# First and third MoE of a four-layer block: gelus issued during the routing into a ring of 16, small work moved to GpSimd

### Which function is being tuned?

```python
logits = tokens @ router_w.T
probs = softmax(logits)
rw, re = top_k(probs, 2)
rw = rw / maximum(rw.sum(-1, keepdims=True), 1e-12)
combine = zeros((N, E)).at[arange(N)[:, None], re].set(rw)
out = tokens
for e in range(E):
    h = gelu(tokens @ w1[e] + b1[e])
    y = h @ w2[e] + b2[e]
    out = out + combine[:, e:e + 1] * y
```

### What was edited?

The gelus of the 16 units of a first or third MoE go to a ring of 16 slots (`deep`), so no slot is used twice; ScalarE starts them without the copy of the gates and takes that copy after its fifth gelu. TensorE issues units 4 to 7 before the transposes of the gates and units 8 and 9 behind them, in place of 6 warm-up matmuls; in the loop it runs 10 units ahead, and spreads one unit at a time instead of two. The gating multiply writes over the gelu's slot. The skip additions and the preparations (32 operations, each waited for) go from VectorE to GpSimd. The steps of the next norm between the multiplies are 4 a unit instead of 3.

```diff
+        AHEAD = 10
+        deep = kvx_mem[:, 0:16 * 512].rearrange("p (a c) -> p a c", a=16)
...
@@ GpSimd
+            def add_skips(m):
+
+                for c in range(chunks):
+                    t = slice(4 * c, 4 * c + 4)
+                    pool.wait_ge(S["src_ready"], chunks * SPL.index(f"ln{2 * m + 1}") + chunks)
+                    nc.gpsimd.tensor_tensor(res[:, t, :], res[:, t, :], xn[:, t, :], ALU.add)\
+                        .then_inc(S["skip_added"], 1)
+
+            def mix_weights():
...
+            def projection_weights():
+
+                done(nc.gpsimd.tensor_tensor(projs[:, :], K["projw"], K["lng"].broadcast_to([P, 64]), ALU.mult))
+                for name, a in (("mix", mix[:, :]), ("projs", projs[:, :])):
+                    done(nc.gpsimd.tensor_scalar(a, a, WSCALE, 1.0, ALU.mult, ALU.mult))
+                    done(nc.gpsimd.tensor_copy(WH[name], a))
+                    nc.gpsimd.tensor_tensor(WL[name], a, WH[name], ALU.subtract).then_inc(S["mix_set"], 1)
...
+            def done(ins):
+
+                prepared[0] += 1
+                ins.then_inc(S["prepared"], 1)
+                pool.wait_ge(S["prepared"], prepared[0])
+
+            add_skips(0)
             pool.wait_ge(S["b2_ready"], 1)
             scale_weights(["convw", "cbT"])
             weight_lows(["convw", "cbT"])
+            mix_weights()
+            projection_weights()
+            pool.wait_ge(S["consts_set"], 6)
+            last_bias()
+            phi_sums()
 
             pool.wait_ge(S["kv1_out"], 1)
...
             nc.gpsimd.tensor_tensor(cb2, K["cbT"], K["cbT"], ALU.mult).then_inc(S["cb_sq"], 1)
+
+            add_skips(2)
@@ ScalarE
-                if m in SPREAD:
-                    act.wait_ge(S["comb_T"], 2 * SPREAD.index(m) + 1)
-                    nc.scalar.activation(cT[0:2 * E, 0:1024], bank[4][0:2 * E, :].bitcast(fp16), ACT.Copy)\
-                        .then_inc(S["comb_act"], 1)
...
                         act.wait_ge(S["h_out"], n + 1)
-                        if n >= DEPTH:
-                            act.wait_ge(S["second_out"], n - DEPTH + 1)
-                        nc.scalar.activation(g[:, n % DEPTH, :], bank[k % 4][:, :], ACT.Gelu,
+                        nc.scalar.activation(deep[:, k, :], bank[k % 4][:, :], ACT.Gelu,
                                              bias=K[f"b1_{m}"][:, k % units[m]:k % units[m] + 1],
                                              scale=1 / WSCALE).then_inc(S["act_out"], 1)
-                        if k >= 7 and k % units[m] == 3:
-                            copy_out(m, k // units[m] - 1)
+                        if k == 4:
+                            act.wait_ge(S["comb_T"], 2 * SPREAD.index(m) + 1)
+                            nc.scalar.activation(cT[0:2 * E, 0:1024], bank[4][0:2 * E, :].bitcast(fp16), ACT.Copy)\
+                                .then_inc(S["comb_act"], 1)
+                        if k == 13:
+                            copy_out(m, 0)
+                    copy_out(m, 1)
+                    copy_out(m, 2)
@@ VectorE
-                    V.tensor_tensor(gw[:, n % DEPTH, :], g[:, n % DEPTH, :], bank[4 + k % 2][:, :], ALU.mult)\
+                    V.tensor_tensor(deep[:, k, :], deep[:, k, :], bank[4 + k % 2][:, :], ALU.mult)\
                         .then_inc(S["weighted"], 1)
-                    if k == 1:
-                        add_skip(0)
...
-                    if m == 0 and k == 4:
-                        mix_weights()
-                    if m == 0 and k == 6:
-                        projection_weights()
-                    if m == 0 and k == 8:
-                        last_bias()
-                    if m == 0 and k == 9:
-                        phi_sums()
...
                     if k > 12:
-                        for step in range(3 * k - 31, 3 * k - 28):
+                        for step in range(4 * k - 44, 4 * k - 40):
                             early_norm(step)
-                for step in range(17, 20 if m == 0 else 24):
-                    early_norm(step)
                 residual(2)
@@ TensorE
                 if m in SPREAD:
+                    for k in range(early_units, 8):
+                        first(k)
                     for j in range(2):
                         pe.wait_ge(S["comb_ready"], 2 * SPREAD.index(m) + j + 1)
...
-                    keep_warm(6)
+                    for k in range(8, AHEAD):
+                        first(k)
...
-                    for k in range(0, N + 2, 2):
-                        if early_units <= k + 2 < N:
-                            first(k + 2)
-                            first(k + 3)
+                    for k in range(N + 2):
                         if k < N:
                             spread(k)
-                            spread(k + 1)
-                        if k >= 6 and k % U == 2:
+                        if k + AHEAD < N:
+                            first(k + AHEAD)
+                        if k >= 7 and k % U == 3:
                             turn_back(k // U - 1)
-                        if m == 0 and k == N - 2:
+                        if k >= 2:
+                            turned_second(k - 2)
+                        if m == 0 and k == 13:
                             residual_transposed(0, 0)
```

More of the change, by code:

```diff
@@ L167, in metaformer @@
         projs = sb("projs", [P, 64])
+        mix_sums = sb("mix_sums", [P, 64])
         pbias = sb("pbias", [P, 64])
@@ L232, in metaformer @@
             "vec_step src_ready high_ready low_ready halves_T chan_act chan_vec weight_scaled weight_high weight_low_pool weight_low_vec weight_low_act low_difference "
-            "consts_set ones_set negid_set mask4_set center_set centred wc_in x_T x_chan wq_centred wq_in res_T res_chan qkv_out qkv_in sq_ready qk_normed q_T q_chan kv_out kv_sq "
+            "prepared consts_set ones_set negid_set mask4_set center_set centred wc_in x_T x_chan wq_centred wq_in res_T res_chan qkv_out qkv_in sq_ready qk_normed q_T q_chan kv_out kv_sq "
             "norm_begun kvn_out heads_ready gate_out gmax_ready gexp_ready gated wf_in wf_out "
@@ L372, in plain_lows @@
                                                 ALU.subtract).then_inc(S["unit_low_pool"], 1)
+            def add_skips(m):
[5 more added lines that the diff above has]
+            def mix_weights():
+                groups = mix[:, :].rearrange("p (t c) -> p t c", c=16)
+                pool.wait_ge(loaded["l1"], 16)
+                done(nc.gpsimd.tensor_tensor(groups, K["fcmask"].rearrange("p (t c) -> p t c", c=16),
+                                             K["fcrep"].unsqueeze(2).broadcast_to([P, 4, 16]), ALU.mult))
+                for h in range(2):
+                    q = slice(64 * h, 64 * h + 64)
+                    done(nc.gpsimd.tensor_tensor(mix[q, :], mix[q, :], K["ident"][q, 64 * h:64 * h + 64], ALU.add))
+                sums = mix_sums[:, 0:4]
+                for a in (mix[:, :], K["fcb"]):
+                    columns = a.rearrange("p (t c) -> p t c", c=16)
+                    done(nc.gpsimd.tensor_tensor(mix_sums[:, 0:32].rearrange("p (t c) -> p t c", c=8),
+                                                 columns[:, :, 0:8], columns[:, :, 8:16], ALU.add))
+                    for n in (4, 2, 1):
+                        halves = mix_sums[:, 0:32].rearrange("p (t c) -> p t c", c=8)
+                        done(nc.gpsimd.tensor_tensor(halves[:, :, 0:n], halves[:, :, 0:n], halves[:, :, n:2 * n],
+                                                     ALU.add))
+                    done(nc.gpsimd.tensor_scalar(mix_sums[:, 32:64].rearrange("p (t c) -> p t c", c=8)[:, :, 0:1],
+                                                 halves[:, :, 0:1], -1 / 16, 1.0, ALU.mult, ALU.mult))
+                    done(nc.gpsimd.tensor_tensor(
+                        columns, columns, mix_sums[:, 32:64:8].unsqueeze(2).broadcast_to([P, 4, 16]), ALU.add))
@@ new lines, in projection_weights, with last_bias @@
+            def projection_weights():
[4 more added lines that the diff above has]
+                    nc.gpsimd.tensor_tensor(WL[name], a, WH[name], ALU.subtract).then_inc(S["mix_set"], 1)
+            def last_bias():
+                done(nc.gpsimd.tensor_scalar(b2low[:, 0:64], K["b2_3"], WSCALE, 1.0, ALU.mult, ALU.mult))
+                done(nc.gpsimd.tensor_scalar(b2low[:, 64:65], K["headmask"][0:16, 0:1], -1.0, 1.0, ALU.add, ALU.mult))
+                done(nc.gpsimd.tensor_copy(b2both[0:16, :], b2low[:, 0:64]))
+                done(nc.gpsimd.tensor_tensor(b2both[0:16, :], b2both[0:16, :],
+                                             b2low[:, 64:65].broadcast_to([16, 64]), ALU.mult))
+                nc.gpsimd.tensor_tensor(b2both[0:16, :], b2both[0:16, :], b2low[:, 0:64], ALU.add)\
+                    .then_inc(S["b2_both"], 1)
@@ new lines, in phi_sums @@
+            def phi_sums():
+                pool.wait_ge(loaded["l2"], 16)
```

(65 more changed lines are left out.)

### Where does the old version spend its time?

One profiled execution on the slowest core, in us unless ns is written; L12 is line 12 of the kernel. 1 busy time (PEld: TensorE's weight loads), 2 busy tenths in 40 slices (PEclk: granted clock), 3 DMA queues, 4 the chain that ended last, 5 costly groups with the idle time before them and its releaser, 6 DMA issues.

```text
span 440.8 us, 8998 instructions
## 1 busy us (share of the span) xinstructions
PE 356.3 (81%) x3356; PEld 204.3 (46%) x3356; DVE 375.1 (85%) x1287; ACT 212.7 (48%) x396; POOL 118.7 (27%) x126
## 2 busy tenths in 40 slices
PE   7879988869987477999999988903699597089994
PEld 3347443435775333666666655601344231046663
DVE  3987788899997688799999997788866978788997
ACT  2483455224103224888887764400355343039993
POOL 4000020100000000888888770000000017404442
PEclk9998999989999688999999999965799885589998
DMA  8900000000000000000000000000000001000000
GB/s 325 405 8 1 0 3 0 4 1 1 0 0 1 1 0 1 1 3 4 1 1 3 2 2 1 2 0 0 1 1 0 2 3 26 20 1 1 14 15 24
DMA packets 2938, 9.73 MB, mean 22 GB/s; under 512 B 592, under 2 KB 1232, under 8 KB 2768
## 3 DMA queue, kind: packets, MB, share of 16 engines
q1 hardware_dynamic: 1376, 5.23, 3.1%
q10 hardware_dynamic: 1008, 3.42, 1.9%
q0 software_dynamic: 512, 0.53, 0.5%
HBM read 8.63 MB, written 0.52 MB: 21 GB/s over the span
## 4 chain that ended last, share of the span: by engine, by line
PE 30%; DVE 22%; issue 4%; ACT 2%; POOL 1%; DMA 1%; DVEq 0%; ACTq 0%
PE bank L1481 8%; PE bank L1482 7%; PE bank L1512 6%; DVE both L964 6%; PE bank L1418 2%; DVE hx L1348 2%; DVE rs L1326 2%; PE bank L1878 2%; PE bank L1876 2%; DVE rs L1346 2%; POOL kvx_mem L389 1%; PE bank L1538 1%; DVE bst L677 1%; DVE xn L700 1%; DVE xn L702 1%
## 5 line engine op out<-in xcount | busy, mean ns | idle before, releaser
L361 POOL TENSOR_TENSOR kvx_mem<-kvx_mem 128x512 f16<-128x512 f32 x64 | 74.2, 1163 | 100.1 <-ACT kvx_mem L496 100.1
L1418 PE MATMUL bank<-xs 128*128 128x512 f16 x185 | 52.1, 442 | 37.1 <-DVE bst L677 35.7
L1512 PE MATMUL bank<-w_high,kvx_mem 128*128 128x64 f16 x768 | 60.0, 193 | 4.5 <-POOL kvx_mem L361 1.8
L1512 PEld LDWEIGHTS bank<-w_high,kvx_mem 128*128 128x128 f16 x768 | 52.6, 98 | 16.6 <-POOL kvx_mem L371 3.4
L1512 PE MATMUL bank<-w_low,kvx_mem 128*128 128x64 f16 x768 | 59.8, 193 | 0.0
L1481 PE MATMUL bank<-xs,w_high 128*128 128x512 f16 x128 | 50.1, 391 | 3.3 <-DVE kvx_mem L1018 2.7
L1512 PEld LDWEIGHTS bank<-w_low,kvx_mem 128*128 128x128 f16 x768 | 49.2, 98 | 7.3
L1418 PEld LDWEIGHTS bank<-xs 128*128 128x128 f16 x185 | 19.9, 111 | 66.1 <-DVE bst L677 37.4
L1482 PE MATMUL bank<-xs,w_low 128*128 128x512 f16 x128 | 50.0, 391 | 0.0
L1018 DVE SCALAR_TENSOR_TENSOR kvx_mem<-kvx_mem,bank 128x512 f32<-128x512 f32 x64 | 43.6, 683 | 4.9 <-ACT kvx_mem L491 3.9
L491 ACT ACTIVATE kvx_mem<-bank 128x512 f32<-128x512 f32 x64 | 38.1, 596 | 19.0 <-PE bank L1482 18.9
(11 more groups left out here) (359 smaller groups left out, 746.8 us busy)
## 6 DMA issues: line engine op xcount, KB each, us to landing
kvx_mem<-in_m SPq DMA_DIRECT2D x1, 2560.0 KB, 13.7
pack_l<-in_l ACTq DMA_DIRECT2D x1, 898.5 KB, 18.7
kvx_mem<-in_m SPq DMA_DIRECT2D x1, 768.0 KB, 18.6
pack_c<-in_c ACTq DMA_DIRECT2D x1, 648.0 KB, 5.8
pack_l<-in_l SPq DMA_DIRECT2D x1, 586.5 KB, 15.5
pack_x<-in_x SPq DMA_DIRECT2D x1, 512.0 KB, 5.5
pack_half<-in_half ACTq DMA_DIRECT2D x1, 512.0 KB, 7.8
pack_c<-in_c ACTq DMA_DIRECT2D x1, 512.0 KB, 14.1
```

The source lines that it names most:

```text
L361: nc.gpsimd.tensor_tensor(gl[:, n % DEPTH, :], gw[:, n % DEPTH, :], gh[:, n % DEPTH, :], ALU.subtract).then_inc(S["unit_low_pool"], 1)
L1418: T.matmul(bank[unused][:, :], xs[:, 0:P], xs[:, 0:512], start=True, stop=True)
L1512: mm = T.matmul(out_bank[:, at + 64 * t:at + 64 * t + 64], part[:, n % DEPTH, P * t:P * t + P], w[f"w2_{m}"][:, 64 * un:64 * un + 64], sta ...
```

### How fast was the old version?

| what | value |
|---|---|
| time, median of 3 runs | 442.5 us (441.62 to 444.39) |
| span of the profiled execution | 440.8 us |
| VectorE (DVE) busy | 375.1 us, 85% |
| TensorE (PE) busy | 356.3 us, 81% |
| ScalarE (ACT) busy | 212.7 us, 48% |
| GpSimd (POOL) busy | 118.7 us, 27% |
| gelu of a unit, ScalarE, line 468 | x32, mean 676 ns |
| gating multiply of a unit, VectorE, line 898 | x32, mean 681 ns |

### What was expected?

VectorE and TensorE by turns were taken to bound both changed MoE stages. Gains of 4 us in the first and 2.3 in the third sum to 6.3, so 436.2 us, range 432.5 to 441.5.

### Faster or slower?

The kernel now needs 0.89% more time.

The changed kernel took 445.98 us (median of 20 runs, 443.73 to 449.44) against 442.39 us (median of 20, 440.52 to 444.61): a ratio of 1.0089, with a 95% interval from 1.0067 to 1.0112. It is slower, by 3.6 us in the medians. The profiled execution has a span of 445.1 us against 440.8 before.

The account below looks back on a forecast made before the run.

Parts of the forecast that it names:

- The additions were counted as removed from VectorE: First and third MoE, VectorE: the skip additions go away, 4 x 0.33 us a stage.
- The memsets were said to begin after the projections anyway: GpSimd: its 32 small operations end near 78 us, and the attention's memsets begin only after the projections.
- The loop was to take 17 us: TensorE's loop, both stages: 18.2 us less 2.6 us, with 1.3 us of waits, 17 us against 22.9 and 20.7.
- The loop was to begin 0.7 and 2 us later: Ahead of the loop: it begins 0.7 us later in the first MoE, 2 us later in the third.
- The gain of the stages: First MoE gains 5 us, its serial tail leaves 4; third gains 1.7 plus 0.6 for the norm's steps, 2.3.
- The rival: GpSimd's 32 operations cost 1.16 us each, delaying the attention's memsets to 104 us: about 447.5 us; slower by over 1%, 0.07.

Follow-up runs that it names:

- both collisions away: The changed kernel with skip additions waiting for the end of the routing and padding memsets for the third projection: 438.49 us, ratio 0.9898 to the kernel before.

### Why was the prediction wrong?

The main cause of the slower kernel is that the skip additions, given to GpSimd, ran at the same time as VectorE's four subtractions that close the norm, and held them: 3.59 us instead of 1.43 in the first MoE, 3.02 instead of 1.43 in the third, both on the path to the routing. With the additions alone moved behind the routing, the kernel took 440.47 us where the kernel before took 440.94, a ratio of 0.9988 instead of 1.0089.

The prediction was 436.2 us, faster by 6.3; measured were 445.98 against 442.39. Step by step:

- **The additions were counted as removed from VectorE, at no cost elsewhere.** This is the step that failed. They took 1.3 us a stage on VectorE, between multiplies; on GpSimd they started the moment the norm's output was there, when VectorE had its most urgent work with two inputs from SBUF. The prediction asked only what GpSimd's operations cost and when they end, not what VectorE does meanwhile. In the first MoE the loss grew: TensorE idled in gaps of 0.3 to 0.5 us, its granted clock over 55 to 64 us fell to 0.81 of full speed (partly at 1.2 GHz) where it had been 1.00, and the warm-up ahead of the gates' transposes took 3.65 us instead of 2.75. The three traces with this collision show that clock and the five without it don't; the gaps were not made in any other way, so that they are what lowered the clock is not shown by itself. The Trainium skill (SBUF — State Buffer, Who interferes with whom) says that "A DVE instruction with two SBUF inputs contends with a GpSimd instruction that reads SBUF"; by that sentence, which the trace here bears out with 3.59 against 1.43 us, the collision was to be foreseen.
- **The memsets were said to begin after the projections anyway.** That they waited for no preparation was right: GpSimd's list ended at 76.6 us, where 78 was predicted (0.08 us for each wait, where 0.1 was taken without a row). But the norm's small steps now lay at the same time, and one scaling of 128x8 numbers took 2.26 us instead of 0.17, held by seven memsets of 2.21 us. With the memsets moved behind the third projection alone the kernel took 443.32 us, ratio 1.0050, and the first MoE ended 2.1 us earlier. The same section of the Trainium skill says that `tensor_scalar` can take the port pair shared with GpSimd; the trace agrees, and the small operations with two inputs that ran during the same memsets before the change, at 0.17 us, were not held.
- **The loop was to take 17 us, from 22.9 and 20.7.** This term of the sum was mis-sized too, by 4.9 us over both stages, against a forecast gain of 6.3. TensorE took 19.5 us in the first MoE and 19.35 in the third, in the changed kernel and with both collisions away alike, and hardly waited (busy 19.5 and 18.5 us of it). The work was put at 18.2 us before the change; over the same stretches TensorE had been busy 20.6 and 19.5 us. And spreading one unit at a time, counted as free, costs 0.13 us a unit by the rows (0.90 against 0.77 us), 2.1 us over 16 units; that is an estimate, no run put the pairs back.
- **The loop was to begin 0.7 and 2 us later.** In the first MoE it began 0.9 us later with both collisions away (64.20 against 63.27), so that was priced rightly; in the kernel as changed it began 4.3 us later, the rest being the collision and the clock. In the third, from VectorE's copy to the first spread, it was 1.95 us more than before (13.05 against 11.10) with the additions alone moved, and 0.6 us less (10.46) with both collisions away: the clock ahead of it had been low for some 7 us in the kernel before (0.68 of full speed over 312 to 320 us) and stayed at 1.00 there.
- **The gain of the stages, 4 us in the first MoE and 2.3 in the third.** With both collisions away, the last residual of the first MoE starts at 84.67 instead of 87.42 us, 2.75 us earlier. In the third, the time from VectorE's copy to the last residual is 32.7 us instead of 34.9, 2.3 us shorter as forecast, but by luck: 1.6 us are the loop's (22.2 against 23.8), where 4.3 were forecast, and the 2 us of delay set against them did not come, with the clock. With the additions alone moved and the clock low there, the same stretch took 35.3 us, longer than before. The kernel with both collisions away took 438.49 against 441.99 us, 3.5 us less: of the 2.75 us only 1.5 were left at the third MoE's start (311.01 against 312.47).
- **The rival (each of the 32 small operations costing 1.16 us, 447.5 us in all) came near in the number and was wrong in the cause.** They took 0.2 to 0.35 us each, their list ended 10 us before the memsets began, and no engine is seen waiting for them.
- **The ring alone was worth nothing measurable.** With all small work back on VectorE the kernel took 440.96 against 440.94 us. In the first MoE VectorE then has hardly any idle time from 69 us to the loop's end, and TensorE waits for its multiplies (0.3, 0.3 and 0.9 us); the gain needs the offload, and the offload needs the right moment.

### What carries over to other kernels?

Work that goes from VectorE to GpSimd has to be placed against VectorE's timeline, not only against its own deadline: look at what VectorE does in the interval in which GpSimd would become free to run it, and give it a wait that puts it beside multiplies with one input in PSUM or beside VectorE's idle time (here the gating multiplies took 0.69 us with GpSimd's small operations beside them, no more than before). When one engine's schedule moves, look again at the old neighbours (here memsets that had never hurt). A stall that opens gaps on TensorE can cost a second time through the granted clock, so read the clock of a stretch before crediting its gain to an edit. And when a loop is cut into finer turns, take the price of a turn from rows: here, by the estimate above, TensorE lost in its turns 2.1 of the 2.6 us that the loop was to be shorter by.

### What did the runs show of the hardware?

- VectorE's and GpSimd's two-input operations of 128x256 held each other to one pace: VectorE's four took 3.59 us in the first MoE instead of 1.43, and GpSimd's four 3.32 instead of 2.77. GpSimd's addition had a mean of 888 ns over both MoEs and 723 ns when it ran beside VectorE's other work. List by lines, GpSimd, of the changed kernel, then of the one with the additions later:

```profile
L383 POOL TENSOR_TENSOR both<-both,xn 128x256 f32<-128x256 f32 x8 | 6.9, 888 | 93.2 <-DVE xn L782 93.2
```

```profile
L383 POOL TENSOR_TENSOR both<-both,xn 128x256 f32<-128x256 f32 x8 | 5.5, 723 | 112.8 <-DVE b2s L938 112.8
```

- A small VectorE operation can be held as long as a large one: one of 128x8 numbers waited out all seven memsets, of 183 to 852 ns each, in three of the traces (2.26 us), and took only 0.55 us in the one with the small work back on VectorE, though it started 0.03 us before the same memsets in each. The section of the Trainium skill named above says that the first to issue has the pair for the whole instruction. That a run of instructions can keep it is what these traces add; by their starts the held scaling was the first (86.25 against 86.28 us), so the rule does not tell who wins here, and why one trace differs was not tried.
